# One planned order per engine for every stage behind the experts, in place of stages one after another

**Trace summary.** One profiled execution on the slowest core, in us unless ns is written; L12 is line 12 of the kernel. 1 busy time (PEld: TensorE's weight loads), 2 busy tenths in 40 slices (PEclk: granted clock), 3 DMA queues, 4 the chain that ended last, 5 costly groups with the idle time before them and its releaser, 6 DMA issues. The chain is left out here.

```text
span 1265.8 us, 17648 instructions; the slowest of 8 cores (1245.5 to 1265.8 us)
## 1 busy us (share of the span) xinstructions
PE 931.7 (74%) x6414; PEld 490.0 (39%) x6414; DVE 774.9 (61%) x1214; ACT 678.8 (54%) x1280; POOL 153.5 (12%) x380
## 2 busy tenths in 40 slices
PE   6546894664665767766677764766999985699997
PEld 5424773322442222223223243331555543155553
DVE  3344213533567999999999023436888822788880
ACT  0333222443435666766667842441787883188787
POOL 4010011103543000000000001102000000100000
PEclk9977985776567897899989876775999997699999
DMA  3697502204963012001101112103122220314100
GB/s 92 169 167 200 107 3 76 60 10 129 131 122 67 1 35 61 20 15 35 30 1 30 30 33 87 51 8 84 36 66 65 51 56 14 84 35 90 42 2 9
DMA packets 75211, 76.05 MB, mean 60 GB/s; under 512 B 10215, under 2 KB 66679, under 8 KB 72983
## 3 DMA queue, kind: packets, MB, share of 16 engines
q1 hardware_dynamic: 75126, 74.93, 26.6%
HBM read 51.62 MB, written 23.09 MB: 59 GB/s over the span
## 5 line engine op out<-in xcount | busy, mean ns | idle before, releaser
L963 ACT ACTIVATE cross_probs<-cross_st_ps,cross_exp_bias 128x512 f32<-128x512 f32 (+1 forms) x624 | 398.5, 693 | 53.1 <-PE cross_st_ps L848 53.1
L831 PE MATMUL cross_s_ps<-ks_cross,qs_cross 128*128 128x512 bf16 (+1 forms) x768 | 233.5, 372 | 79.6 <-DVE cross_rest L1032 54.2
L1042 DVE TENSOR_REDUCE cross_partial<-cross_s_ps 128x1 f32<-128x512 f32 (+1 forms) x416 | 251.5, 662 | 53.8 <-PE cross_s_ps L831 53.8
L848 PE MATMUL cross_st_ps<-qs_cross,ks_cross 128*128 128x256 bf16 (+1 forms) x1248 | 239.0, 280 | 12.9 <-ACT cross_probs L963 10.2
L951 ACT ACTIVATE cross_below<-cross_st_ps 128x512 bf16<-128x512 f32 (+1 forms) x208 | 125.2, 602 | 103.8 <-PE cross_st_ps L848 103.3
L869 PE MATMUL cross_pv_ps<-cross_probs,cross_v_pad 128*32 128x256 f32 (+1 forms) x2496 | 177.9, 401 | 2.3 <-ACT cross_probs L963 2.1
L848 PEld LDWEIGHTS cross_st_ps<-qs_cross,ks_cross 128*128 128x128 bf16 (+1 forms) x1248 | 110.2, 101 | 116.4 <-ACT cross_probs L963 33.4
L831 PEld LDWEIGHTS cross_s_ps<-ks_cross,qs_cross 128*128 128x128 bf16 x768 | 69.7, 103 | 192.8 <-DVE cross_rest L1032 64.8
L1028 DVE MAX8 cross_top_a<-cross_s_ps 128x8 f32<-128x1601 f32 x64 | 116.4, 1819 | 44.3 <-PE cross_s_ps L831 44.3
L1020 DVE MAX8 cross_top_b<-cross_rest 128x8 f32<-128x1601 f32 x64 | 116.3, 1819 | 0.0
L1032 DVE MATCH_REPLACE8 cross_rest<-cross_top_a,cross_s_ps 128x1601 f32<-128x1601 f32 x64 | 116.2, 1816 | 0.0
(11 more groups left out here) (264 smaller groups left out, 1019.1 us busy)
## 6 DMA issues: line engine op xcount, KB each, us to landing
ks_cross<-k_cross SPq DMA_DIRECT2D x72, 300.2 KB
cross_v_nat<-v_cross SPq DMA_DIRECT2D x6, 768.0 KB
k_cross<-w_first_sb SPq DMA_DIRECT2D x24, 192.0 KB
qs_cross<-q_parts SPq DMA_DIRECT2D x24, 150.0 KB, 6.9
q_parts<-cross_q_parts SPq DMA_DIRECT2D x18, 192.0 KB, 2.2
v_cross<-w_mod_sb SPq DMA_DIRECT2D x24, 128.0 KB
qs_self<-q_parts SPq DMA_DIRECT2D x16, 150.0 KB, 2.6
k_cross<-ctx_parts SPq DMA_DIRECT2D x6, 384.0 KB, 7.3
```

Of the source, the lines that this page charges most:

```text
L831: last = pe.matmul(s_ps[:, at:at + c1 - c0], qs[g][:, h, qt * 128:qt * 128 + 128], ks[g][:, h, c0:c1], start=True, stop=True)
L848: last = pe.matmul(bank("unit", s, u)[0:size[c], i * nq * 128:(i + 1) * nq * 128], ks[g][:, h, c * 128:c * 128 + size[c]], qs[g][:, h, q0 ...
L963: act.activation(probs[0:n, at_chunk % P_RING, p0:p0 + BANK], bank("unit", s, u)[0:n, :], ACT.Exp, bias=exp_bias[0:n, :]).then_inc(p_ready, 1)
L1042: dve.tensor_reduce(out, s_ps[:, at:at + k * width].rearrange("p (k n) -> p k n", k=k), AX.X, ALU.max, negate=True).then_inc(s_free, 1)
```

**Starting point.**

| stretch, us | what runs | us | PE busy | DVE busy | ACT busy | PE clock |
|---|---|---|---|---|---|---|
| 180 to 240 | last experts; self1 from 199.75 | 60 | 37.41 | 21.16 | 15.82 | 0.60 |
| 240 to 278 | self1 | 38 | 27.60 | 14.35 | 18.08 | 0.87 |
| 287 to 400 | cross1, with the side work | 113 | 64.15 | 64.39 | 46.01 | 0.57 to 0.67 |
| 400 to 697 | cross1 | 297 | 212.43 | 288.65 | 198.12 | 0.91 |
| 697 to 740 | the last units of cross1 | 43 | 33.62 | 1.29 | 33.59 | 0.91 |
| 740 to 882 | first MLP, self2, q of cross2 | 142 | 88.53 | 60.16 | 46.42 | 0.50 to 0.73 |
| 882 to 1036 | cross2 | 154 | 150.43 | 115.44 | 124.70 | 0.98 |
| 1036 to 1084 | second MLP, q of cross3 | 48 | 24.80 | 10.01 | 17.19 | 0.58 to 0.79 |
| 1084 to 1266 | cross3 | 182 | 169.07 | 130.61 | 129.80 | 0.95 |

**Computes.**

```python
x = L0(x, cond, ctx)                      # evidence and experts: not touched by the change
# L1
h = ln(x) * (1 + sc) + sh;  x = x + g * self_attn(h)         # 16 heads of 8, windows of 64 tokens, rolled by 32
h = ln(x) * (1 + sc) + sh                                    # then the 16 largest of 1601 scores per query:
top_s, top_i = top_k(q @ k.T / sqrt(8), 16); x = x + g * (softmax(top_s) @ v[top_i]) @ w_co
h = ln(x) * (1 + sc) + sh;  x = x + g * swiglu(h)            # 128 -> 2 x 512 -> 128
# L2
x = x + g * self_attn(ln(x) * (1 + sc) + sh)                 # full, 256 x 256
x = x + cross_attn(ln(x), ctx)                               # softmax over all 1601
x = x + g * gelu_mlp(ln(x) * (1 + sc) + sh)
# L3
x = x + cross_attn(ada_ln(x), ada_ln(ctx))                   # softmax over all 1601
```

**Patch.** All blocks behind the experts become one block, `net`. Two lanes share the engines: lane x has the six cross attentions (three layers, two batches each), lane s the four self attentions. `plan` lists every piece of work of both batches with its engine, an assumed length, what it comes after, a rank, and the PSUM bank that it takes or gives back; `arrange` runs the list against a model of the engines while the program is built, and what comes out is one fixed order per engine and a bank for each piece. Each engine then carries out its list in that order, with semaphores as before. Batch 0 goes ahead with its MLP, self attention and projections while batch 1 is in a cross attention, and the other way round.

Some pieces are changed too. Self1 only makes the half of the scores in which its windows lie (128 keys for 128 queries), with q, k and v rolled. Values are stored with a column of ones after each head, and TensorE reads them where they lie, so that GpSimd's copies into padded tiles are gone. The layer norms' square root moves from ScalarE to a power on GpSimd. The clearing of the operand tiles falls away, since matmuls now read only the rows that are filled. The side work has the lowest rank and two buffers in place of four.

```diff
-PACE = {"topk": (34, 8, 5, 6, 8, 11, 14), "cross": (34, 3, 3, 4, 6, 8, 10), "self": (7, 2, 1, 1, 2, 3, 4)}
...
+LANES = ("x", "s")
+STAGES = ("qkv1", "q1", "mlp1", "qkv2", "q2", "mlp2", "q3")
+EPS = {"q3": 1e-5}
+SELF_OF, CROSS_OF = {"qkv1": 0, "qkv2": 1}, {"q1": 0, "q2": 1, "q3": 2}
+SPLITS = {"qkv1": 2, "qkv2": 2, "q1": 1, "q2": 1, "q3": 1}
...
+    def fills(self, n):
+        kind = self.steps[n][3]
+        if kind == "topk":
+            return [[(t, c0, min(LC, c0 + BANK), c0) for c0 in range(0, LC, BANK)] for t in range(HQ * QT)]
+        if kind == "cross":
+            return ([[(t, c0, c0 + BANK, 0)] for t in range(HQ * QT) for c0 in range(0, TAIL, BANK)]
+                    + [[(t, TAIL, LC, (t - t0) * (LC - TAIL)) for t in range(t0, t0 + HQ)] for t0 in range(0, HQ * QT, HQ)])
+        if kind == "window":
+            return [[(h * QT + qt, qt * 128, qt * 128 + 128, h * 128) for h in range(HQ)] for qt in range(QT)]
+        return [[(h * QT + qt, 0, T, (h - h0) * T) for h in (h0, h0 + 1)] for qt in range(QT) for h0 in (0, 2)]
+    def units(self, n):
+        if self.steps[n][3] == "window":
+            return [(c, tuple(range(HQ))) for c in range(self.chunks)]
+        return [(c, (h, h + 1)) for c in range(self.chunks) for h in (0, 2)]
+def plan(lanes):
+    tasks = {}
+    def add(engine, name, length, after, rank, takes=None, gives=()):
+        assert name not in tasks, name
+        tasks[name] = (engine, length, after, rank, takes, gives)
+    x, s = lanes["x"], lanes["s"]
+    side_of = {}
+    for j, (layer, b, _, _) in enumerate(SIDE_ITEMS):
+        side_of[layer, b] = j
+    def small(b, t, after):
+        name, rank = STAGES[t], -1000 + 10 * t + b
+        one = "early" if b == 0 and t < 2 else "one"
+        add("DVE", ("stats", b, t), 0.85, after, rank)
+        add("POOL", ("root", b, t), 1.1, [(("stats", b, t), 0.15)], rank)
...
+        add("SP", ("store", b, t), 0.3, [(("lo", b, t), 0.15)] + ([(("vadd", b, t), 0.15)] if both else []), rank)
+        return [(("store", b, t), 2.2)]
+    def attend(lane, a, ready):
+        l, (b, layer, kind) = lane.lane, lane.instances[a]
...
+            for i in range(nf):
+                rank = base + g - 1 - lead + i / nf if l == "x" else base
+                after = loaded if i == 0 else [(("fill", l, n, i - 1), 0)]
+                if i == 0 and n > 0:
+                    after = after + [(("fill", l, n - 1, len(lane.fills(n - 1)) - 1), 0)]
+                if kind == "topk":
+                    add("PE", ("fill", l, n, i), 0.75, after, rank, ("four", ("fill", l, n, i)))
+                    follow = [(("second", l, n, i - 2), 0)] if i > 1 else [(("second", l, n - 1, nf - 2 + i), 0)] if n > 0 else []
+                    add("DVE", ("red", l, n, i), 3.8, [(("fill", l, n, i), 0.15)] + follow, rank, None, [("fill", l, n, i)])
+                    earlier = [(("second", l, n, i - 1), 0)] if i > 0 else [(("second", l, n - 1, nf - 1), 0)] if n > 0 else []
+                    add("DVE", ("second", l, n, i), 1.85, [(("red", l, n, i), 0)] + earlier, rank)
+                else:
+                    whole = kind == "cross" and i < nf - 2
+                    add("PE", ("fill", l, n, i), 0.23 if kind == "cross" else 0.5, after, rank,
+                        ("score" if l == "x" else one, ("fill", l, n, i)))
+                    free = [(("split", l, n - 2), 0.15)] if i == 0 and n >= 2 else []
+                    if i > 0 or n > 0:
+                        free = free + [(("red", l, n, i - 1) if i > 0 else ("red", l, n - 1, len(lane.fills(n - 1)) - 1), 0)]
+                    add("DVE", ("red", l, n, i), 0.67 if whole or kind != "cross" else 0.4, [(("fill", l, n, i), 0.15)] + free, rank,
+                        None, [("fill", l, n, i)])
+            soon = base + g - 1 if l == "x" else base
+            known = [(("second" if kind == "topk" else "red", l, n, nf - 1), 0.1)]
+            if l == "x":
+                free = [(("split", l, n - 2), 0.15)] if n >= 2 else []
+                add("DVE", ("known", l, n), 1.0 if kind == "topk" else 0.3, known + free, soon - 0.5)
+                known = [(("known", l, n), 0.15)]
+            add("POOL", ("split", l, n), 1.2, known + ([(("shiftT", l, n - 1), 0.15)] if n > 0 else []), -2000)
+            add("PE", ("shiftT", l, n), 0.2, [(("split", l, n), 0.15)], -2000, (one, ("shiftT", l, n)))
+            free = [(("shiftD", l, n - 2), 2.0)] if n >= 2 else []
+            add("ACT", ("shiftC", l, n), 0.3, [(("shiftT", l, n), 0.2)] + free, -2000, None, [("shiftT", l, n)])
+            add("SP", ("shiftD", l, n), 0.06, [(("shiftC", l, n), 0.15)], -2000)
...
+    for j, (layer, b, r, n) in enumerate(SIDE_ITEMS):
+        rank, part = 500 + j, n / T
+        add("SP", ("sidein", j), 0.06, [(("side", j - SIDE), 0.2)] if j >= SIDE else [], rank)
+        add("PE", ("side", j), 1.4, [(("sidein", j), 2.2)], rank, ("one", ("side", j)))
+        free = [(("sidekeep", j - SIDE), 2.2)] if j >= SIDE else []
+        add("ACT", ("sidea", j), 1.35, [(("side", j), 0.2)] + free, rank, None, [("side", j)])
+        add("POOL", ("sidel", j), 1.4, [(("sidea", j), 0.15)], rank)
+        add("ACT", ("sidem", j), 0.42, [(("sidel", j), 0.15)], rank)
+        add("POOL", ("sidelo", j), 0.68, [(("sidem", j), 0.15)], rank)
+        add("SP", ("sidekeep", j), 0.12, [(("sidelo", j), 0.15)], rank)
+    for b in range(B):
+        ready = []
+        for t, name in enumerate(STAGES):
+            ready = small(b, t, ready)
+            if name in SELF_OF:
+                ready = attend(s, SELF_OF[name] * B + b, ready)
+            elif name in CROSS_OF:
+                ready = attend(x, CROSS_OF[name] * B + b, ready)
+        add("SP", ("out", b), 0.06, ready, 0)
+    return tasks
+def arrange(tasks):
+    engines = ("PE", "ACT", "DVE", "POOL", "SP")
+    free_at, order = {e: 0.0 for e in engines}, {e: [] for e in engines}
+    end, slot, before = {}, {}, {}
+    slots = {("bank", i): (0.0, None) for i in range(8)}
+    slots.update({("probs", i): (0.0, None) for i in range(P_RING)})
...
+    def choices(what):
+        if what == "probs":
+            return [("probs", i) for i in range(P_RING)]
+        if what == "sums":
+            return [("bank", 7)]
+        if what == "score":
+            return [("bank", i) for i in (0, 1, 2)]
+        single = [("bank", i) for i in (4, 5, 6)]
+        if topk_left["reds"] == 0:
+            single.append(("bank", 3))
+        if what == "early" and topk_left["fills"] == len(topk):
+            single += [("bank", i) for i in range(4)]
+        if what != "unit" and topk_left["reds"] == 0:
+            single += [("bank", i) for i in range(3)]
+        return single
+    def places(what):
+        if what == "four":
+            at = [("bank", i) for i in range(4)]
+            return None if any(p in held for p in at) else (at, max(slots[p][0] for p in at))
+        at = [p for p in choices(what) if p not in held]
+        if not at:
+            return None
+        best = min(at, key=lambda p: (slots[p][0], p))
+        return [best], slots[best][0]
+    while any(ready.values()):
+        found = None
+        for e in engines:
+            able = []
+            for name, at in ready[e].items():
+                task, place = tasks[name], None
+                start = max(at, free_at[e])
+                if task[4]:
+                    place = places(task[4][0])
+                    if place is None:
+                        continue
+                    start = max(start, place[1] + (0.15 if place[1] else 0.0))
+                able.append((start, task[3], name, place))
+            if able:
+                soonest = min(start for start, *_ in able)
+                if found is None or soonest < found[0]:
+                    best = min((x for x in able if x[0] <= soonest + 0.1), key=lambda x: (x[1], x[0]))
+                    found = (soonest, best, e)
+        assert found, "nothing can go on"
+        _, (start, _, name, place), e = found
+        _, length, _, _, takes, gives = tasks[name]
+        del ready[e][name]
+        order[e].append(name)
+        finish = start + length
+        free_at[e] = end[name] = finish
...
+    return order, slot, before, end
...
+    order, slot, before, _ = arrange(plan(lanes))
...
+                def fill(l, n, i):
+                    a, b, g, kind = lanes[l].steps[n]
...
                     if i == 0:
+                        pe.wait_ge(store["k_loaded"][l][g], 16 * PARTS * (a + 1))
+                        pe.wait_ge(store["q_loaded"][l][g], 16 * (a + 1))
+                    take(pe, "fill", l, n, i)
+                    out = psum[:, slot["fill", l, n, i][0]:slot["fill", l, n, i][-1] + 1, :].rearrange("p k n -> p (k n)")
+                    rows_q = ROWS_QUERY[kind]
+                    for t, c0, c1, at in lanes[l].fills(n)[i]:
+                        h, qt = divmod(t, QT)
```

(149 more changed lines are left out.)

1297 lines of the change are left out of this document (629 added, 668 removed).

**Outcome.** Faster: a run takes 8.2% less time than it did.

The changed kernel takes 1162.34 us (median of 4 runs, 1159.9 to 1182.13) against 1264.03 us before on the same chip: a ratio of 0.918, 95% interval 0.911 to 0.926. The longest of the four, 1182.13 us, is a run in which the cores of one die had a lower granted clock (0.78 to 0.80) than the others (0.81 to 0.83). The span of the slowest core in the profile is 1158.0 us.

The account below looks back on a forecast made before the run. VectorE was taken to bound the top 16 and TensorE the part behind it: start near 255 us, about 400 to 655, 405 to 1060, some 45 of gaps and end, together 1105 us, range 1050 to 1175.

Parts of the forecast that it names:

- the two plain cross attentions: Cross2 and cross3, behind the top 16: not shortened by the change, still about 320 us on TensorE.
- Start of the top 16: Self1 and q of batch 0 alone, with half of the scores: about 55 us, so a start near 255 us.
- Top 16: 64 tiles in cross1: 349 us on VectorE, some 25 us of the other lane's small work, plus waits: about 400 us.
- VectorE's waits: In the top 16: waits for TensorE, which was to be at some 85 to 90% of that time; 26 us.
- Behind it: From the top 16's end near 655 us: TensorE's 405 us to 1060, then some 45 us to 1105.
- TensorE's work: Behind the top 16: last units 25, cross2 and cross3 320, remaining MLPs, self2 and projections 60; 405 us.
- the gaps and the end: Gaps where batch 1's chain to q2 does not fit under batch 0's cross2, plus last projection and store: some 45 us.
- The way to the other side: Slower case: wrong assumed lengths hold up both batches; 255 + 540 + 540, about 1335 us; slower by over 1% had chance 0.07.

**Why the prediction was right in direction and 57 us short.**

**The main cause.** The kernel became 8% faster because one batch's MLP, self attention and projections now run while the other batch's cross attention fills an engine. This is shown, not only argued: with every other part of the change kept and only the two batches made to pass through the stages together again, the kernel took 1283.34 us against 1277.02 us for the kernel before on the same chip (ratio 1.0055), where the changed kernel took 1174.29 us (0.919). All of the gain went with the overlap. VectorE and TensorE have nearly the same busy time behind the experts before and after (about 706 and 794 us before, 699 and 797 us after); their idle time fell, TensorE's from 273 to 162 us.

**Where it came from.** I forecast that the top 16 and the two plain cross attentions keep their length and that the stretches between them vanish. That held behind the top 16: 578.3 us from the last MAX8 to the end became 448.1, TensorE is busy for 94% of it (415.87 of 442 us), and with both batches passing through the stages together it was 579.4 again. It did not hold for the top 16, which became 32.2 us longer from its first tile to its last. The Trainium skill's page "Perfetto Trace Analysis", section "Optimization Strategy", says that a kernel whose most-contended engine changes over time may gain from interleaving these regimes; the trace agrees, by those 130 us, less the 32 that the top 16 lost.

**The sum, term by term.** I forecast 1105 us; the profiled span is 1158.0, so 53 us are missing in it.

- *Start of the top 16 (its first MAX8): forecast 255, measured 289.1 (+34).* I allowed 55 us for the projections, self1 and q of batch 0. The trace has 32 us until the first operands of self1 are loaded (199 to 231), 34 us for self1 (231 to 265) and 24 us for q (265 to 289): 90 us. No engine is busy for more than 57 of them, so it is a chain of steps that wait for each other; what the halved scores of self1 save in it was not tried. Nor does it run alone. The side work (keys and values of the two later cross attentions), which before the change loaded its first input at 300.7 us, now does so at 202.2 us, and shares the queue and the engines with the chain. With the side work put off until the top 16 had begun, the top 16 started at 273.7 us, against 299.4 for the changed kernel on the same chip: some 26 us of the miss there go with the side work, and some 19 (273.7 - 255) with the chain itself. The forecast gave this side work no time here.
- *Top 16: forecast 400, measured 427 (+27).* Its work on VectorE is 116.7 + 116.9 + 116.3 = 350 us, as forecast, and the other work there is 29 us (379 - 350) where I had 25. The term that was mis-sized is VectorE's waits: 48 us against 26. I had read VectorE's share from 400 to 697 us of the kernel before, where it waits for 8 of 297 us; over its whole top 16 it already waited for 45 of 394 us, 38 of them before 400 us, where its side work runs. After the change 20 us of waits lie before 400 us and 28 behind. Of these 28 only 8.0 are waits for the top 16's own scores; 11.0 are pieces of the self attentions, MLP and projections that stand in VectorE's fixed list and wait for TensorE. The view lists the line, what it waited for, the total in us, how often, and the longest, from 400 to 716 us:

```profile
DVE net_top_a L1297 <- PE net_psum L1041: 8.0, 6, 4.6
DVE net_inv_s L1345 <- PE net_psum L1096: 4.1, 2, 3.1
DVE net_stat_s L1311 <- PE net_psum L1041: 3.7, 3, 1.7
DVE w_mod_sb L1424 <- PE net_psum L1159: 1.9, 1, 1.9
DVE w_mod_sb L1408 <- PE net_psum L1136: 1.3, 1, 1.3
```

  A full TensorE does not explain them: it is busy for 324.91 of the 427 us, 76%, where I had assumed 85 to 90%. So the overlap has its own price here. With both batches passing through the stages together the 64 tiles took 377.0 us from the first to the last start, in the changed kernel on the same chip 429.3 (381.8 and 422.6 as medians of the eight cores).
- *Behind it: forecast 450, measured 442 (-8).* This is near by two misses that nearly cancel: TensorE's work is 416 us where I had 405, and the gaps and the end take 26 where I had 45.

**The way to the other side.** I named wrong assumed lengths as what could make it slower, up to 1335 us, since each engine follows one fixed list. (That sum took 540 us for the top 16, which is 349 us at 65%; with the 25 us of other work it would be 575.) Such lengths were there, but cost 2% and not the gain. The plan takes 2.2 us from the issue of a side store to its landing, and 0.06 to 0.3 us of the queue for a whole group of issues. The timeline of the changed kernel shows, for two successive side stores, the issue, and then the ScalarE instruction that waited for the earlier one, with its idle time in brackets:

```profile
295.45 0.37 SPq L941 DMA_DIRECT2D k_cross<-net_side_parts  x1
...
296.39 0.48 SPq L941 DMA_DIRECT2D k_cross<-net_side_parts  x1
...
300.52 0.47 ACT L1269 ACTIVATE net_side_parts<-net_psum,cols_sb 128x256 bf16<-128x256 f32 x1 [3.88 <-DMA k_cross<-net_side_parts]
```

That is 5.1 us from issue to use, and the issues alone take 0.37 and 0.48 us. ScalarE stood still for such stores for 64.5 us in all, and whatever came behind them in its list stood still too:

```profile
ACT net_side_parts L1269 <- DMA k_cross<-net_side_parts: 64.5, 14, 9.6
```

With the side stores' landing in the plan set to 5 us and the queue's time to about 0.5 us an issue, in eight places, and nothing else changed, the kernel took 1149.54 us against 1174.29 on the same chip. That these waits of ScalarE are the 2% is not shown: they fell only to 51.3 us from 74.8 on that chip, and with the side work put off they fell to 38.2 us while the time rose to 1185.29. The Trainium skill's page "DMA: Bandwidth & Descriptors", section "Anatomy of one DMA — SWDGE (gpsimd) path", gives about 2 us plus the bytes at 436 GB/s for a transfer issued by GpSimd, which would be an estimate of 2.5 us for 192 KB; these stores are issued by SyncE, and the trace shows 5.1 us, which decides.

**What stays open.** The split of the late start between the chain of batch 0 and the side work rests on one kernel with the side work put off, in which batch 1's self1 still ran beside the chain. What the cheaper pieces are worth is open too. With both batches passing through the stages together, TensorE was busy for 836 us behind the experts against 780 before the change (medians of eight cores, on two chips), at a mean granted clock of 0.78 to 0.79 on the cores of that profiled execution against 0.84 to 0.86. In the stretches about cross2 and cross3, which TensorE fills, it was busy for 337.65 us against 319.50. So a lower clock may hide part of what the pieces save. It also means that not all of the overlap's gain is idle time: of the 110 us between the median spans of that kernel and the changed one, 68 are idle time of TensorE and 40 are busy time (836 against 796, the changed kernel's clock being 0.81 to 0.83). Why the clock differs was not tried.

**What to carry to other kernels.**

When the page shows stages that fill different engines in turn, and independent items pass through them together, put the items out of phase: the sum of the chain-bound stretches is the most that can be won, and what the other item's pieces cost in the filled stage goes off it (about 41 us of the top 16 here, against 129 won behind it). Price the filled stage with the work that moves into it and with the idle time that it already has over its whole length, not over its best part. A fixed order per engine is only as good as the lengths it was made from: take those of transfers from the trace, landing and queue time included, and look for pieces that wait at the head of an engine's list in front of urgent work.

**What I had not expected of the hardware.**

- TensorE's granted clock in the top 16 is lower after the change: 0.91 from 400 to 697 us before, 0.81, 0.67 and 0.81 in the three stretches from 400 to 716 us after. The work that joined in does not explain all of it: with both batches passing through the stages together, no other stage runs under the top 16, and the clock from 400 to 697 us was 0.82. What lowers it, and what that costs there, was not measured by itself.
- SyncE's queue took 0.36 to 0.57 us for each issue here, so that the stores and first loads of both batches' q, k and v, with three issues of the side work among them, keep it nearly full from 216.8 to 231.2 us, just when batch 0 waits for its operands (x3 is three issues):

```profile
216.78 1.50 SPq L920 DMA_DIRECT2D q_parts<-w_mod_sb  x3
218.32 0.54 SPq L923 DMA_DIRECT2D k_self<-w_mod_sb  x1
...
221.06 1.72 SPq L920 DMA_DIRECT2D q_parts<-w_first_sb  x3
...
224.56 1.27 SPq L425 DMA_DIRECT2D ks_self<-k_self  x3
...
229.55 1.18 SPq L425 DMA_DIRECT2D ks_self<-k_self  x3
```
